# One kernel, last layer: the final sum moved to VectorE, the bias row left to GpSimd, rows spread by TensorE

### Which function is being tuned?

```python
def quant_linear(x, w, b):
    xq, s_in = quant_act_uint8(x)             # one step size for the whole tensor
    wq, s_w = quant_weight_int8_perchannel(w)
    bq = quant_bias_int32(b, s_in, s_w)
    return jnp.einsum('btd,fd->btf', xq, wq) + bq
h = jax.nn.relu(quant_linear(x, w1, b1))      # 512 -> 2048
return quant_linear(h, w2, b2)                # 2048 -> 512
...
x = x + _L0_xattn_ref(ctx_1024, _layernorm(x, axis=-1))
x = x + _L0_ffn_ref(_layernorm(x, axis=-1), L0_ffn_w1, L0_ffn_b1, L0_ffn_w2, L0_ffn_b2)
```

### What does the change do?

ScalarE no longer touches the residual. GpSimd adds only the bias row. VectorE does the final sum, residual plus mean (as a per-row scalar) plus ybuf, in one instruction for a tile, one tile behind the scaling. The two rows are made by four 128x128 TensorE products each, of a broadcast column with the identity: the scales ahead of the filler products, the bias after the first batch. The first batch is scaled and rounded in ten pieces (four of 1 tile, six of 2), and TensorE goes through it piece by piece with the four row tiles inside.

```diff
@@ -268,14 +265,15 @@
         layer2_done = sem("layer2_done")
         output_scaled = sem("output_scaled")
         sum_ready = sem("sum_ready")
-        last_sum_ready = sem("last_sum_ready")
         out_written = [sem(f"out_written{n}") for n in range(2)]
-        w2_scales_out = sem("w2_scales_out")
         w2_scales_row = sem("w2_scales_row")
         biases_in = sem("biases_in")
         bias2_ready = sem("bias2_ready")
-        bias2_out = sem("bias2_out")
         bias2_row = sem("bias2_row")
+        bias2_row_in = sem("bias2_row_in")
+
+        def pieces(i):
+            return [(f, 1) for f in range(4)] + [(f, 2) for f in range(4, NF, 2)] if i == 0 else [(f, 4) for f in range(0, NF, 4)]
 
         block = stack.enter_context(nc.Block())
 
@@ -361,10 +359,6 @@
                 sp.wait_ge(x2_ready, (b + 1) * Q)
                 sp.dma_start(x2_dram[b], X[:, b, :, :]).then_inc(x2_spilled, 16)
 
-            sp.wait_ge(w2_scales_out, 16)
-            sp.wait_ge(gathered, NT)
-            sp.dma_start(s2row, s2_dram.rearrange("n (o p) -> o (n p)", o=1).broadcast_to([P,
-                         D])).then_inc(w2_scales_row, 16)
             for n in range(4):
                 for g in range(4):
                     sp.wait_ge(hidden_ready, n * NF + 4 * g + 4)
@@ -374,7 +368,7 @@
             def come_back(m):
 
                 n, g = m // 4, m % 4
-                sp.wait_ge(hidden_rounded, m + 4)
+                sp.wait_ge(hidden_rounded, m + 7 if n else 2 * g + 4)
                 if g == 0:
                     sp.wait_ge(hidden_spilled[n], 64)
                 sp.dma_start(H[n][:, 4 * g:4 * g + 4, :],
@@ -389,24 +383,13 @@
                         come_back(back[i])
                     sp.wait_ge(out_written[i % 2], 16 * (i // 2))
                 sp.dma_start(XB[:, i % 2, :, :], x2_dram[order[i]]).then_inc(x2_back[i % 2], 16)
-                if i == 0:
-
-                    sp.wait_ge(bias2_ready, 1)
-                    with nc.allow_non_contiguous_dma(reason="512 words"):
-                        sp.dma_start(b2_dram.rearrange("n p -> p n"), aff[:, 1, 0:K]).then_inc(bias2_out, 16)
-                    sp.wait_ge(bias2_out, 16)
-                    sp.dma_start(b2row, b2_dram.rearrange("n (o p) -> o (n p)", o=1)
-                                 .broadcast_to([P, D])).then_inc(bias2_row, 16)
                 for m in range(back[i] + (2 <= i < B - 1), back[i + 1]):
                     come_back(m)
                 if i >= 1:
                     sp.wait_ge(sum_ready, Q * i)
                     sp.dma_start(out_v[order[i - 1]], XB[:, (i - 1) % 2, :, :]).then_inc(out_written[(i - 1) % 2], 16)
             for q in range(Q):
-                if q < Q - 1:
-                    sp.wait_ge(sum_ready, Q * (B - 1) + q + 1)
-                else:
-                    sp.wait_ge(last_sum_ready, 1)
+                sp.wait_ge(sum_ready, Q * (B - 1) + q + 1)
                 sp.dma_start(out_v[order[B - 1]][:, q, :], XB[:, (B - 1) % 2, q,
                              :]).then_inc(out_written[(B - 1) % 2], 16)
             sp.wait_ge(out_written[0], 16 * B // 2)
@@ -450,24 +433,11 @@
                                           ALU.add)
                 ins.then_inc(tokens_scaled, 1)
 
-            pool.wait_ge(bias2_row, 16)
-
-            def finish(pair, odd, tiles):
-
+            pool.wait_ge(bias2_row_in, 1)
+            for i in range(B):
+                pool.wait_ge(x2_back[i % 2], 16 * (i // 2 + 1))
                 for q in range(Q):
-                    pool.wait_ge(x2_whole, pair * (2 * Q) + (odd * Q + q + 1))
-                    g.tensor_tensor(XB[:, odd, q, :], XB[:, odd, q, :], b2row, ALU.add).then_inc(x2_biased, 1)
-                for q in range(tiles):
-                    n = pair * (2 * Q) + (odd * Q + q)
-                    pool.wait_ge(x2_biased, n + 1)
-                    pool.wait_ge(output_scaled, n + 1)
-                    g.tensor_tensor(XB[:, odd, q, :], XB[:, odd, q, :], ybuf[:, q, :], ALU.add).then_inc(sum_ready, 1)
-
-            with pool.Fori(0, B // 2 - 1) as pair:
-                finish(pair, 0, Q)
-                finish(pair, 1, Q)
-            finish(B // 2 - 1, 0, Q)
-            finish(B // 2 - 1, 1, Q - 1)
+                    g.tensor_tensor(XB[:, i % 2, q, :], XB[:, i % 2, q, :], b2row, ALU.add).then_inc(x2_biased, 1)
 
         @block.scalar
         def _(act):
@@ -580,9 +550,6 @@
                              bias=unmagic[:, :]).then_inc(w2_rounded, 1)
                 for n in range(NF + 4 * t, NF + 4 * t + 4):
                     turned(n)
-
-            with nc.allow_non_contiguous_dma(reason="512 words, off the critical path"):
-                act.dma_start(s2_dram.rearrange("n p -> p n"), wsc[:, 1, NF:NF + 4]).then_inc(w2_scales_out, 16)
 
             def square(n):
                 act.wait_ge(x2_ready, n + 1)
@@ -624,25 +591,13 @@
                                  scale=aff[:, 0, f:f + 1]).then_inc(hidden_ready, 1)
             act.wait_ge(means_turned, 1)
             a.activation(mean2[:, :, :], bank[5][:, 0:NT].rearrange("p (q b) -> p q b", q=Q), ID).then_inc(means_back, 1)
-            act.wait_ge(means_back, 1)
             act.wait_ge(step_known, 2)
-
-            def whole(i):
-                act.wait_ge(x2_back[i % 2], 16 * (i // 2 + 1))
-                for q in range(Q):
-                    a.activation(XB[:, i % 2, q, :], XB[:, i % 2, q, :], ID, bias=mean2[:, q, order[i]:order[i] + 1]).then_inc(x2_whole, 1)
-
             for i in range(B):
-                for g in range(4):
-                    if i >= 4:
-                        act.wait_ge(hidden_back[i - 4], 64)
-
-                    for f, m in [(f, 1) for f in range(4)] if i + g == 0 else [(4 * g, 4)]:
-                        a.activation(H[i % 4][:, f:f + m, :], H[i % 4][:, f:f + m, :], ID,
-                                     bias=magic[:, :], scale=qsc[:, 1, 1:2]).then_inc(hidden_scaled, 1)
-                if i >= 1:
-                    whole(i - 1)
-            whole(B - 1)
+                if i >= 4:
+                    act.wait_ge(hidden_back[i - 4], 64)
+                for f, m in pieces(i):
+                    a.activation(H[i % 4][:, f:f + m, :], H[i % 4][:, f:f + m, :], ID,
+                                 bias=magic[:, :], scale=qsc[:, 1, 1:2]).then_inc(hidden_scaled, 1)
 
         @block.vector
         def _(dve):
@@ -1023,34 +978,42 @@
             step_size(1, hmax[:, :])
 
             def hidden(i):
-                for g in range(4):
-                    if i >= 2 and g == 0:
-                        dve.wait_ge(layer2_done, Q * (i - 1))
-                    for f, m in [(f, 1) for f in range(4)] if i + g == 0 else [(4 * g, 4)]:
-                        dve.wait_ge(hidden_scaled, f + 1 if m == 1 else 4 * i + g + 4)
-                        v.tensor_scalar(HQ[:, i % 2, f:f + m, :], H[i % 4][:, f:f + m, :], MAGIC, 255.0,
-                                        ALU.subtract, ALU.min).then_inc(hidden_rounded, 1)
-                    if i + g == 0:
-                        link(v.tensor_scalar(aff[:, 0, 0:K], wsc[:, 1, NF:NF + K], qsc[:, 1, 0:1], None, ALU.mult))
-                        on_grid(aff[:, 1, 0:K], bcol[:, NF:NF + K], aff[:, 0, 0:K],
-                                [aff[:, 2 + i, 0:K] for i in range(4)], bias2_ready)
+                if i >= 2:
+                    dve.wait_ge(layer2_done, Q * (i - 1))
+                for n, (f, m) in enumerate(pieces(i)):
+                    dve.wait_ge(hidden_scaled, n + 1 + (4 * i + 6 if i else 0))
+                    v.tensor_scalar(HQ[:, i % 2, f:f + m, :], H[i % 4][:, f:f + m, :], MAGIC, 255.0,
+                                    ALU.subtract, ALU.min).then_inc(hidden_rounded, 1)
 
             hidden(0)
-            dve.wait_ge(w2_scales_row, 16)
-            link(v.tensor_scalar(s2row, s2row, qsc[:, 1, 0:1], None, ALU.mult))
+            dve.wait_ge(w2_scales_row, 1)
+            link(v.tensor_scalar(s2row, bank[6][:, :], qsc[:, 1, 0:1], None, ALU.mult))
+            link(v.tensor_scalar(aff[:, 0, 0:K], wsc[:, 1, NF:NF + K], qsc[:, 1, 0:1], None, ALU.mult))
+            on_grid(aff[:, 1, 0:K], bcol[:, NF:NF + K], aff[:, 0, 0:K], [aff[:, 2 + i, 0:K] for i in range(4)], bias2_ready)
+
+            def whole(n):
+                i, q = n // Q, n % Q
+                dve.wait_ge(output_scaled, n + 1)
+                dve.wait_ge(x2_biased, n + 1)
+                v.scalar_tensor_tensor(out=XB[:, i % 2, q, :], in0=XB[:, i % 2, q, :], scalar=mean2[:, q, order[i]:order[i] + 1],
+                                       in1=ybuf[:, q, :], op0=ALU.add, op1=ALU.add).then_inc(sum_ready, 1)
+
             for i in range(B):
                 if i + 1 < B:
                     hidden(i + 1)
+                if i == 0:
+                    dve.wait_ge(means_back, 1)
+                    dve.wait_ge(bias2_row, 1)
+                    v.tensor_copy(b2row, bank[7][:, :]).then_inc(bias2_row_in, 1)
```

(36 more changed lines are left out.)

### What did one profiled run look like?

One profiled execution on the slowest core, in us unless ns is written; L12 is line 12 of the kernel. 1 busy time (PEld: TensorE's weight loads), 2 busy tenths in 40 slices (PEclk: granted clock), 3 DMA queues, 4 the chain that ended last, 5 costly groups with the idle time before them and its releaser, 6 DMA issues.

```text
span 523.0 us, 6219 instructions
## 1 busy us (share of the span) xinstructions
PE 377.7 (72%) x1800; PEld 183.1 (35%) x1800; DVE 390.9 (75%) x1289; ACT 317.8 (61%) x454; POOL 158.1 (30%) x132
## 2 busy tenths in 40 slices
PE   2988772231003444799779999999989999999591
PEld 2654441120001121433234444444434444444230
DVE  5988875699999998677659987666777876866152
ACT  2655458994000444566558888888879966864360
POOL 2044343000000000220049200000000699999377
PEclk9988988555555555599969999999999999999887
DMA  8997945106200000065607676300020769898814
GB/s 275 341 322 138 204 58 73 24 2 240 84 2 1 0 1 1 1 170 232 252 29 298 267 300 271 130 0 0 2 80 1 335 248 387 308 372 306 336 55 160
DMA packets 33912, 82.47 MB, mean 158 GB/s; under 512 B 15409, under 2 KB 15774, under 8 KB 26972
## 3 DMA queue, kind: packets, MB, share of 16 engines
q1 hardware_dynamic: 33358, 82.18, 45.5%
q10 hardware_dynamic: 528, 0.00, 0.0%
HBM read 45.73 MB, written 36.45 MB: 157 GB/s over the span
## 4 chain that ended last, share of the span: by engine, by line
PE 32%; DVE 23%; DMA 16%; issue 10%; SPq 7%; POOL 7%; ACT 4%; POOLq 0%; ACTq 0%; DVEq 0%
PE bank L1202 22%; DMA cost_dram<-big 8%; PE bank L1154 6%; POOL w1q_store L464 4%; DVE big L875 4%; DVE big L801 4%; SPq L304 3%; DVE big L809 2%; DMA out<-w1q_store 2%; ACT big L641 2%; DVE part L849 2%; DVE big L811 2%; DMA b_dram<-aff 2%; POOL w1q_store L459 2%; PE bank L1183 2%
## 5 line engine op out<-in xcount | busy, mean ns | idle before, releaser
L1202 PE MATMUL bank<-xq_store,w1q_store 128*128 (+1 forms) x512 | 115.5, 385 | 0.9 <-DVE xq_store L983 0.9
L623 ACT ACTIVATE big<-bank,aff 128x512 f32<-128x512 f32 x128 | 99.4, 778 | 21.7 <-PE bank L1202 9.5
L1253 PE MATMUL bank<-w2q_store,xq_store 128*128 128x512 bf16 x448 | 99.8, 385 | 6.5 <-DVE xq_store L1031 6.3
L459 POOL TENSOR_TENSOR w1q_store<-w1q_store,ctx_rows 128x512 f32<-128x512 f32 x32 | 49.9, 1590 | 130.9 <-DMA ctx_rows<-b_dram 119.2
L1031 DVE TENSOR_SCALAR xq_store<-big 128x2048 bf16<-128x2048 f32 (+1 forms) x35 | 55.4, 1603 | 29.8 <-ACT big L641 27.0
L1000 DVE TENSOR_REDUCE hmax<-big 128x1 f32<-128x2048 f32 x30 | 68.0, 2280 | 11.8 <-ACT big L623 11.7
L641 ACT ACTIVATE big<-big,magic,qsc 128x2048 f32<-128x2048 f32 (+1 forms) x35 | 65.1, 1935 | 17.8 <-DMA big<-h_dram 15.2
L1202 PEld LDWEIGHTS bank<-xq_store,w1q_store 128*128 128x128 bf16 x512 | 50.1, 99 | 60.0 <-issue 4.7
L1253 PEld LDWEIGHTS bank<-w2q_store,xq_store 128*128 128x128 bf16 x448 | 43.9, 99 | 62.2 <-DVE xq_store L1031 9.3
L1130 PE MATMUL bank<-walked,walk 128*128 128x1 bf16 x91 | 16.9, 186 | 64.9 <-DVE big L875 64.8
L464 POOL TENSOR_TENSOR w1q_store<-w1q_store,ybuf 128x512 f32<-128x512 f32 x31 | 48.7, 1599 | 0.0
(11 more groups left out here) (159 smaller groups left out, 593.9 us busy)
## 6 DMA issues: line engine op xcount, KB each, us to landing
h_dram<-big SPq DMA_DIRECT2D x16, 1024.0 KB, 3.9
big<-h_dram SPq DMA_DIRECT2D x16, 1024.0 KB, 7.9
x_dram<-big SPq DMA_DIRECT2D x8, 1024.0 KB, 3.9
w1q_store<-x_dram SPq DMA_DIRECT2D x8, 1024.0 KB, 5.0
big<-in_x SPq DMA_DIRECT2D x7, 1024.0 KB, 16.0
out<-w1q_store SPq DMA_DIRECT2D x7, 1024.0 KB, 5.2
xq_store<-in_L_ffn_w SPq DMA_DIRECT2D x2, 2048.0 KB, 16.6
xq_store<-in_L_ffn_w SPq DMA_DIRECT2D x1, 4096.0 KB, 12.5
```

The costliest lines, as they stand in the source:

```text
L459: g.tensor_tensor(XB[:, odd, q, :], XB[:, odd, q, :], b2row, ALU.add).then_inc(x2_biased, 1)
L623: a.activation(H[n % 4][:, f, :], bank[f % 6][:, :], ACT.Relu, bias=aff[:, 1, f:f + 1], scale=aff[:, 0, f:f + 1]).then_inc(hidden_ready, 1)
L1202: last = t.matmul(bank[f % 6][:, :], W1[:, k, f * P:f * P + P], tokens(k), start=(k == 0), stop=(k == K - 1))
L1253: last = t.matmul(bank[4 * odd + q][:, :], HQ[:, odd, f, q * P:q * P + P], W2[:, f, :], start=(f == 0), stop=(f == NF - 1))
```

### How fast was the old version?

| before | |
|---|---|
| time, median of 3 runs | 526.88 us |
| profiled execution | 524.84 us, its span 523.0 us |
| busy in the span: TensorE, VectorE, ScalarE, GpSimd | 72%, 75%, 61%, 30% |
| last layer's first product starts, last product ends | 390.63 us, 512.57 us |
| GpSimd busy from 410 to 480 us | all of it |
| one GpSimd add of 128x512 (bias row; final sum) | 1.59 us; 1.60 us |
| VectorE: scaling of one finished tile | 0.69 us |
| ScalarE: multiplying four hidden tiles | 2.08 us |
| TensorE: spreading one column into 128x128 | 0.24 us |
| TensorE's filler products ahead of the step's spreading | end at 388.20 us |
| the maximum of h is there | 387.56 us |
| GpSimd's last sum ends | 519.83 us |

### What was predicted before the run?

TensorE was taken to set the last layer's pace: second batch from 406.3, seven batches (96.9) to 503.2, then 0.69, about 0.7 and about 3.2 to 507.8, about 511.8 in timed runs, plus 1.7: 513.5 us, range 509.5 to 519.

### Did it help?

Change in run time: +0.61%.

The changed kernel is slower: 529.89 us against 526.39 us (medians of 20 runs each, taken together), ratio 1.0061 with a 95% interval of 1.0037 to 1.0085. The profiled execution took 530.47 us, its span 528.7 us. Forecast were 513.5 us and a range of 509.5 to 519.

What follows compares the result with a forecast made beforehand.

Steps and rivals of the forecast that it cites:

- sums on VectorE right behind TensorE: Last layer: VectorE sums closely after TensorE's products, GpSimd's work is halved, and the fifth output is written near 464 us.
- the last hidden load: Before the last batch: the load, queued behind the fifth output's write, lands near 477 us, so TensorE does not pause.
- the tail: After the last product: one scaling (0.69 us), one sum (about 0.7) and a last write (about 3.2).
- the scale row's products ahead of the fillers: Start of the last layer: four spreading products ahead of the fillers cost about 0.9 us.
- the bias row's products: After the last layer's first batch: four more TensorE products for the bias row cost 0.9 us.
- the small pieces: Last layer's first batch: small first pieces give back about 1.8 us.
- VectorE's pace: Last layer: VectorE takes about 13.5 us a batch, as GpSimd is busy less than half of the time.
- the feared 18 us: Last layer: every VectorE instruction takes its slow duration, 18 us a batch; VectorE sets the pace, kernel about 539 us.
- TensorE's seven batches: Last layer from the second batch on: seven batches without a pause take 96.9 us, from 406.3 to 503.2.
- VectorE's waits: Allowance of 1.7 us added to the forecast time for waits of VectorE.
- The slower outcome: Whole kernel ends slower than before, chance 0.04; the strongest way named was VectorE setting the pace, about 539 us.

### Why was the prediction wrong?

Where a time is counted from the layer's start, that is the start of the last layer's first product: 390.63 us in the kernel before, 392.76 in the changed one, 395.29 in the one with each batch's fourth sum put back into its batch. Counted so, a forecast time is taken from 391.5, the forecast start (390.63 + 0.9).

- The main cause: the change sums each tile only after the next tile's scaling, and at a batch's end this puts the fourth sum behind the next batch's first scaling, and so behind the rounding of the batch after that. The batch's output waits for that sum, and in the one SyncE queue the hidden and residual loads wait for the output. With each fourth sum put right behind its own scaling, and nothing else changed, the kernel took 511.64 us against 522.38 for the kernel before (ratio 0.9782) and, again, 512.08 against 524.14 (0.9751); with the sums as the change has them it took 529.89 against 526.39 (1.0061).
- The step that failed was "sums on VectorE right behind TensorE", by which the fifth output was put near 464. It was issued at 483.77, and the first at 427.56, when three of its four sums had been done at 417.4. The code of the loop was in the diff; its instruction order at the batch boundary was not followed through. So the change took one delay away and put another in its place: before, the first output left 33.3 us after the layer's start, behind eight adds of GpSimd (410.10 to 423.93); after, it left at 34.8, behind a rounding on VectorE; with the sums in place at 26.1.
- From it came the second miss, the last hidden load: forecast to land near 477, it landed at 497.6. From that landing the products' end follows in both kernels, 20.8 us later: four multiplications on ScalarE (8.05 us), a rounding (1.23), 52 products (11.40) and the short steps between give 512.6 before and 518.4 after. A part of this miss is not the late sum: even with the sums in place the load landed 93.4 us after the layer's start, where 85.5 were forecast. Most of that is the fifth output again, which went after 79.1 us where 72.5 were forecast: VectorE was rounding until 74.0 us after the layer's start (469.26) and then took 5.0 us for the batch's four scalings and sums, and TensorE itself ended that batch near 73 (an estimate, 13.84 a batch back from its end at 509.90; forecast 70.2). The rest, from that output to the landing, took 14.2 us, 13 forecast. From the first output to the last hidden load 67.8 us pass in the kernel before, 70.1 in the changed one and 67.2 with the sums in place, at 344, 329 and 354 GB/s; in three more kernels (only the sixth batch's sum put back; GpSimd's adds taken out; two loads issued earlier) it is 66.9 to 73.1. So an output released late moves the last load by about as much, give or take these few microseconds; how much of the 67 us is the DMA rate, and how much the pace at which the later outputs come, was not separated. The Trainium skill, page DMA: Bandwidth & Descriptors, section Specifications, gives about 358 GB/s as a core's limit on the HBM side. The means of these traces lie below it, but stretches of 3.6 us show up to 427, so it was no ceiling here.
- The third miss was the tail, forecast at 4.6 us (scaling, sum, write) and measured at 10.3: the last residual load stood behind the sixth output, and that behind the last batch's rounding. With the sixth batch's sum alone put back the tail was 4.6 us, and the kernel took 0.9985 of the time before, in place of 1.0061.
- Right were the smaller terms: the scale row's products ahead of the fillers delayed the step's spreading by 1.0 us (the gap from the maximum to the spreading went from 0.64 to 1.61 us; forecast 0.9), and the bias row's products took 0.9. The first batch took 1.9 us less (13.8 us, was 15.7; forecast 1.8); the small pieces did this together with the bias arithmetic on VectorE, which the change moved behind that batch's rounding, and the two were not told apart.
- VectorE's pace was forecast at 13.5 us a batch. It shows best with the sums in place, where VectorE was busy without a gap from 421.3 to 485.8: from one batch's rounding to the next 14.3, 12.7, 14.3 and 11.7 us, 13.2 on the mean, against TensorE's 13.84. That is right, with little to spare, and the feared 18 us did not come. In the changed kernel the same steps took 13.9, 13.4, 15.5 and 15.2 us, but with waits of 2.0 us and more in the last three.
- GpSimd's slowing is real: in the third batch's rounding four instructions took 8.93 us, and 4.62 with the adds taken out. It costs TensorE more than its two pauses of 0.64 and 1.18 us. The 384 products from the second batch on took 87.2 us (407.47 to 494.67), where they took 83.04 before and 83.34 with the adds taken out; a part of this is a granted clock of 0.54, near the lower level of 1.2 GHz, from 426.3 to 430 us, right behind the pauses. With the sums in place TensorE's seven batches still took 3.2 us more than the 96.9 forecast, where 1.7 were added for VectorE's waits. VectorE copies the bias row only behind the second batch's rounding (410.21), and GpSimd starts at 410.98; whether an earlier copy would spare the pauses was not tried.
- With the sums in place the total comes near the forecast: 119.2 us from the layer's start to the end, where the forecast's terms give 116.3 (507.8 - 391.5) and 118.0 with the allowance for waits. That is in part luck: the fifth output came 6.6 us and the last load 7.9 us later than forecast, and TensorE was not held up only because its last batch needed the load no earlier.
- The slower outcome had been given a chance of 0.04, by another way, VectorE setting the pace. That an output could wait at the boundary between two batches was not among the rivals.

### What carries over to other kernels?

Where an in-order engine works one item behind, look at the boundary of each group: the last item is then held by all that the engine does first for the next group. Follow the release of an output through the queue that issues it, for every load behind it waits too, and where the DMA engines are busy for nearly all of the rest (91% here), little of the DMA time lost early is made up. An engine that runs below the pace on average, as VectorE did here with 13.2 us against TensorE's 13.84, says nothing about when one given instruction of it comes.

### What did the runs show of the hardware?

A rounding of 128x2048 on VectorE took 1.16 us (4.62 for four) with GpSimd quiet and 2.23 (8.93 for four) beside its adds; the scaling out of PSUM took 0.68 in both cases, and a sum of two operands in SBUF 0.74 quiet and 1.15 to 1.67 beside an add. Each add of GpSimd took 1.23 us with VectorE quiet and 1.78 in a stream of eight beside VectorE. The Trainium skill, page SBUF — State Buffer, section Who interferes with whom, says that a tensor_scalar, which such a rounding is, can enter a mode that uses a port pair shared with GpSimd, and that whichever of the two issues first holds the pair for its whole instruction while the other is blocked. The trace fits this: 1.08 us more for each rounding is near one add of GpSimd with VectorE quiet (4.93 us for four, 1.23 each).

In the changed kernel's pause of 6.45 us ahead of the last batch TensorE's granted clock fell. From 499 to 503 us it was 0.50, the lower level of 1.2 GHz, and the twelve products from 501.11 on took 4.94 us, where twelve at full clock are 2.6 (0.216 each); from 505 us on it was 1.00 again. It cost nothing here, as the last 52 products began at 507.00, right behind the last rounding at 506.95.
